# Cross-attention loop body of eight units instead of four, with two groups of TensorE products one slot later

## The edit

The loop's body holds eight units and makes 3 trips (units 2 to 25); units 26 to 33 are straight code. TensorE transposes x in slot 5, behind the att products, and ScalarE takes it out in slot 6. The second half of q.Wk is made in slot 10 in place of 9 and taken out in slot 11 in place of 10. What is computed is the same.

```diff
-            with eng.Fori(0, NU // 4 - 1) as i:
-                for u0 in range(2, 6):
+            with eng.Fori(0, NU // 8 - 1) as i:
+                for u0 in range(2, 10):
                     for c in range(NC):
-                        slot(i, u0, c)
-            for u0 in range(NU - 2, NU + 2):
+                        slot(i * 2, u0, c)
+            for u0 in range(NU - 6, NU + 2):
...
 # ScalarE
-                if next_q(u0) and c == 5:
+                if next_q(u0) and c == 6:
                     take_xT(i + (u0 + 2) // 4)
...
 # ScalarE and VectorE
-                if next_qk(u0) and c in (8, 10):
-                    take_qk(i + (u0 + 1) // 4, qk_half(u0), c // 2 - 4, (ps_x, ps_y))
+                if next_qk(u0) and c in (8, 11):
+                    take_qk(i + (u0 + 1) // 4, qk_half(u0), c // 11, (ps_x, ps_y))
...
 # TensorE
-                if next_q(u0) and c == 4:
-                    pe.wait_ge(rinv_ready, i * 4 + (u0 - 1))
-                    transpose_x(i + (u0 + 2) // 4)
                 if finished(u0) and c == 5:
...
                     last.then_inc(att_ps, 1)
+                if next_q(u0) and c == 5:
+                    pe.wait_ge(rinv_ready, i * 4 + (u0 - 1))
+                    transpose_x(i + (u0 + 2) // 4)
...
-                if next_qk(u0) and c in (7, 9):
+                if next_qk(u0) and c in (7, 10):
                     k = u0 // 4 + u0 % 4 // 3
-                    if c == 9:
+                    if c == 10:
                         pe.wait_ge(qk_ready, i * 8 + (8 * k + 4 * qk_half(u0) + 2))
...
-                    make_qk(qk_half(u0), c // 2 - 3, (ps_x, ps_y))
+                    make_qk(qk_half(u0), c // 10, (ps_x, ps_y))
```

## The program it belongs to

```python
def _L0_xattn_ref(x, context, Wq, Wk, Wv, Wo):
    q = (x @ Wq).reshape(B, L, H, DH).transpose(0, 2, 1, 3)
    k = (context @ Wk).reshape(B, R, H, DH).transpose(0, 2, 1, 3)
    v = (context @ Wv).reshape(B, R, H, DH).transpose(0, 2, 1, 3)
    scores = jnp.einsum('bhld,bhrd->bhlr', q, k) * SCALE
    attn = jax.nn.softmax(scores, axis=-1)
    out = jnp.einsum('bhlr,bhrd->bhld', attn, v)
    out = out.transpose(0, 2, 1, 3).reshape(B, L, INNER)
    return out @ Wo
x = x + _L0_xattn_ref(_layernorm(x, axis=-1), ctx_1024, Wq, Wk, Wv, Wo)
x = x + self_attention(_layernorm(x))
x = x + experts(_layernorm(x))
```

## Where the time went without the edit

| | before |
|---|---|
| time, median of 3 runs | 1707.35 us (1706.93 to 1707.8) |
| the profiled execution: its own time, and its span | 1708.84 us, 1707.0 us |
| TensorE matmul (PE) | 1638.3 us busy, 96% of the span |
| TensorE weight load (PEld) | 1295.4 us, 76% |
| VectorE (DVE) | 1202.1 us, 70% |
| ScalarE (ACT) | 987.8 us, 58% |
| GpSimd (POOL) | 964.8 us, 57% |
| granted TensorE clock, mean | 0.989 of full speed |

### One profiled run, no edit

One profiled execution on the slowest core, in us unless ns is written; L12 is line 12 of the kernel. 1 busy time (PEld: TensorE's weight loads), 2 busy tenths in 40 slices (PEclk: granted clock), 3 DMA queues, 4 the chain that ended last, 5 costly groups with the idle time before them and its releaser, 6 DMA issues. The chain is left out here.

```text
span 1707.0 us, 27726 instructions
## 1 busy us (share of the span) xinstructions
PE 1638.3 (96%) x8912; PEld 1295.4 (76%) x8912; DVE 1202.1 (70%) x1747; ACT 987.8 (58%) x1671; POOL 964.8 (57%) x622
## 2 busy tenths in 40 slices
PE   5899999999999999999999999999999987999999
PEld 4677777777777777777777787778777764788888
DVE  3767776777677767776777677767777885956555
ACT  3656665666566656666666566656666661444332
POOL 2557565756575656565756575656565763842120
PEclk9999999999999999999999999999999998989999
DMA  5202020202020201010111011111111002001110
GB/s 183 78 10 69 10 69 12 69 10 69 12 64 15 68 9 50 31 56 16 47 32 48 32 47 32 47 34 47 32 47 32 19 1 80 1 19 38 55 37 25
DMA packets 59362, 70.49 MB, mean 41 GB/s; under 512 B 3632, under 2 KB 58304, under 8 KB 59200
## 3 DMA queue, kind: packets, MB, share of 16 engines
q1 hardware_dynamic: 59200, 68.49, 12.8%
HBM read 67.43 MB, written 1.05 MB: 40 GB/s over the span
## 5 line engine op out<-in xcount | busy, mean ns | idle before, releaser
L269 POOL TENSOR_TENSOR pT_lo<-pex,pT_hi 128x512 fp32r<-128x512 f32 (+1 forms) x416 | 592.6, 1435 | 211.6 <-ACT pT_hi L335 210.1
L329 ACT ACTIVATE sT<-ps_s 128x512 f32<-128x512 f32 (+1 forms) x416 | 248.0, 596 | 473.9 <-DVE smax L466 382.4
L553 PE MATMUL ps_s<-qk_hi,ctxT_hi 128*128 128x512 f32 (+1 forms) x832 | 341.4, 410 | 15.7 <-issue 8.8
L466 DVE TENSOR_TENSOR smax<-ps_s,smax 128x512 f32<-128x512 f32 (+1 forms) x352 | 241.5, 686 | 162.4 <-PE ps_s L553 161.8
L435 DVE TENSOR_TENSOR acc<-acc,pex 128x512 f32<-128x512 f32 (+1 forms) x352 | 347.7, 988 | 0.0
L567 PE MATMUL ps_o<-pT_hi,ctx_hi 128*128 128x512 f32 (+1 forms) x832 | 334.2, 402 | 4.6 <-POOL pT_lo L269 3.5
L567 PE MATMUL ps_o<-pT_lo,ctx_hi 128*128 128x512 f32 (+1 forms) x832 | 329.9, 396 | 0.0
L553 PE MATMUL ps_s<-qk_lo,ctxT_hi 128*128 128x512 f32 (+1 forms) x832 | 329.7, 396 | 0.0
L553 PE MATMUL ps_s<-qk_hi,ctxT_lo 128*128 128x512 f32 (+1 forms) x832 | 328.6, 395 | 0.0
L567 PE MATMUL ps_o<-pT_hi,ctx_lo 128*128 128x512 f32 (+1 forms) x832 | 327.7, 394 | 0.0
L455 DVE TENSOR_TENSOR pex<-sT,ps_m 128x512 f32<-128x512 f32 (+1 forms) x416 | 277.6, 674 | 16.3 <-PE ps_m L592 15.9
(11 more groups left out here) (160 smaller groups left out, 1898.5 us busy)
## 6 DMA issues: line engine op xcount, KB each, us to landing
ctx_raw<-in_ctx_dram SPq DMA_DIRECT2D x64, 384.0 KB, 3.8
ctxT_raw<-in_ctxT_dram SPq DMA_DIRECT2D x48, 384.0 KB, 4.0
w_raw<-in_experts_dram SPq DMA_DIRECT2D x10, 768.0 KB, 4.7
ctxT_raw<-in_ctxT_dram SPq DMA_DIRECT2D x16, 449.0 KB, 3.5
ctx_raw<-in_ctx_dram SPq DMA_DIRECT2D x16, 65.0 KB
wq<-in_Wq_dram SPq DMA_DIRECT2D x1, 1024.0 KB, 5.3
wkT<-in_WkT_dram SPq DMA_DIRECT2D x1, 1024.0 KB, 7.8
wv<-in_Wv_dram SPq DMA_DIRECT2D x1, 1024.0 KB, 7.3
```

The source lines that it names most:

```text
L269: pool.tensor_tensor(pT_lo[0:w, m0 % NH_, :], pex[0:w, m0 % NP_, :], pT_hi[0:w, m0 % NH_, :].bitcast(F32), ALU.subtract).then_inc(lo_done, 1)
L329: act.activation(sT[0:w, c, :], ps_s[0:w, BANK[c], :], ACT.Copy).then_inc(s_ready, 1)
L466: dve.tensor_tensor(smax[0:w, :], ps_s[0:w, BANK[c], :], before, ALU.max).then_inc(max_done, 1)
L553: last = pe.matmul(ps_s[0:w, BANK[c], :], a[:, t, keys(c)], b[:, u0 % 2, t, u0 // 2 % 2, :], start=t == 0 and k == 0, stop=t == KT - 1 and ...
```

## Timing with the edit

Change in run time: -0.61%.

The changed kernel takes 1696.12 us (median of 4 runs, 1695.47 to 1697.43) where the kernel before takes 1707.14 us in the runs of the same comparison: a ratio of 0.9939, with a 95% interval of 0.9925 to 0.9953. That is 11.0 us less.

The account below looks back on a forecast made before the run. TensorE was taken to bound the cross attention between 50 and 1400 us. Terms of 6 + 6 + 2.5 us, about 14.5 to 15 us, off 1707.35 us gave 1692.5 us; no range of times was given.

Parts of the forecast that it names:

- The steps between loop trips: TensorE, cross-attention loop: six steps of about 1.5 us; four go with three trips for seven, gaining about 6 us.
- The strongest case against it: Step cost follows body code, and both moved groups wait as long at next use: about 1708 us; no chance given.
- The transposing of x: TensorE: the 0.93 us wait for reciprocals in 7 units, 6.5 us, goes behind the att products; 6 us counted.
- The margin at the product q = x.Wq (`make_q`): ScalarE has x out at 289.95 us, `make_q` starts at 290.16 us: just in time, 0.5 us left for misses.
- The second half of q.Wk: TensorE, slot 10: of 14 waits, 4.9 us, about half returns at the next unit's scores; 2.5 us gain stays.

## Afterwards

### Why the prediction was right, and which of its terms was wrong

The prediction was 1692.5 us; the kernel took 1696.12 us. The direction was right, with 11.0 us gained of 14.8 us forecast. Of its three terms two were right in mechanism, one of them a quarter too small, and the third had the wrong sign.

**The ruling cause.** TensorE bounds the cross attention, and two stalls of its own stream, the step between loop trips and the wait of the transposing of x for the reciprocals, were taken out without coming back. Moving x behind the att products alone makes the kernel 8.1 us faster (1699.09 us), eight units in the loop's body alone 6.3 us (1700.85 us), both together 14.3 us (1692.88 us). Against that stands the move of the second half of q.Wk: alone it makes the kernel 8.0 us slower (1715.13 us), and in the whole change it takes back 3.2 us by the medians. Counted from unit 2 to the last unit of the cross attention, where executions differ less, the three parts alone measure -8.2, -6.3 and +5.4 us in this order, and the move of q.Wk takes back 4.1 us of the whole change.

**The steps between loop trips: about 6 us forecast, 6.3 us measured.** Four of six boundaries went, and each was worth 1.5 to 2.0 us: the units across them shrank from between 44.1 and 44.6 us to 42.6 us. The forecast read this from the distance of two matmul starts (1.89 us at a boundary where 0.23 us is usual). The strongest case against it, that a boundary costs in proportion to the body, does not occur: a boundary of the eight-unit body costs 1.25 to 1.8 us of idle time over the kernels that have one, where one of the four-unit body costs 1.2 to 1.7 us. The Trainium skill, "Advanced Engine Details and Errata", section "Control Flow Timing", gives about 0.1 us for a compare and branch; the boundary measured here, 1.2 to 1.8 us of idle time on TensorE, is over ten times that, and by the page's figure the four boundaries would have been an estimated 0.4 us. So the branch alone doesn't make up the boundary; what a loop costs TensorE is read at its boundary in the trace.

**The transposing of x: 6 us forecast, 8.1 us measured.** The forecast was that TensorE would no longer wait for the reciprocals, since behind the att products they are long done. That wait left TensorE's stream and came back nowhere. The margin at the product q = x.Wq (`make_q`), which uses the transposed x next, was forecast as just enough; it is 0.3 us in the changed trace, and no wait stands there. The term was too small because it took the idle time from the view of waits (0.93 us) and deducted 0.5 us for misses. Each unit got 1.18 us shorter: two starts lay 1.32 us apart where 0.23 us is usual, so 1.1 us were lost, and the view counts only from the modelled end of the matmul before. The Trainium skill, "Perfetto Trace Analysis", section "Tensor Engine Instruction (MATMUL, LD_WEIGHTS)", says that the profiler estimates the end of a matmul; this trace is in keeping with it, with 0.93 us shown for about 1.1 us lost.

**The second half of q.Wk: a gain of 2.5 us forecast, a loss measured.** This is the step that failed. The prediction saw that the result would be needed two slots later, by its count the distance that had made its products wait before, and then let half of the 4.9 us of waits come back. (Counted alike, from making to next use, it is three slots, 10 to the next unit's 0, against two, 7 to 9.) There was no row for that half. What came back was more than the whole: the 14 waits show 6.6 us, and the 14 units that hold them take 595.2 us in all where they took 590.6 us before. The reason is ScalarE's order: it has to take the products out of PSUM before VectorE can form the low part that the scores need. Its taking was moved too, and in slot 11 it stands behind the copy, the exponential and the rounding of a chunk whose maximum is not there yet, so the low part is ready 0.5 us after TensorE has reached the next unit's scores (219.79 against 219.29 us in one unit). With ScalarE's taking left at the end of slot 10 and all else as in the change, those 14 waits are gone, the 14 units take 585.2 us, and the kernel takes 1687.19 us. With the move of q.Wk alone, done so, on the kernel before, it takes 1699.86 us, 8.1 us less, where the change's own version is 8.0 us slower. So the products were rightly moved, and ScalarE's taking should have stayed.

**What makes the total look better than its parts.** The forecast was too low on x by 2.1 us and too high on q.Wk by 5.7 to 6.6 us (2.5 us of gain forecast, 3.2 to 4.1 us of loss measured in the whole change). That the first hid part of the second, so that the total came within 3.6 us, was luck.

**A better version.** With ScalarE's taking in slot 10 and no loop at all, the kernel takes 1683.3 to 1683.8 us, 24 us under the kernel before. Straight code for all units was not slower anywhere: from unit 2 on each unit is as long as in the loop, within 0.1 us, or shorter.

### What to carry to other kernels

When a product is moved to a later slot, follow it to its next reader along every engine that handles it, in each engine's own order: the distance that counts is from the end of the taker's queue to the reader, and moving the taker along with the maker can cost more than the wait that is removed. Read what a stall on TensorE is worth from the distance between starts, not from the idle time shown. And when an expected remainder ("half comes back") has no row behind it, reckon with the whole wait on both sides.

### What the runs showed of the hardware that was not expected

**One code, two lengths.** All kernels here share the code behind the cross attention, and one kernel was run twice under two names. Up to the last unit of the cross attention its two traces agree to 0.16 us (1352.78 and 1352.62 us); the rest took 329.1 us in one and 322.9 us in the other. The busy time by stretch (span, PE, PEld, DVE, ACT, POOL, granted clock, DMA share, GB/s), in the first:

```profile
1352.00:1380.00 28.00, 25.46 (x133) 17.47 (x131) 24.29 (x40) 19.97 (x32) 22.13 (x15) 1.00 0.00 1
1380.00:1420.00 40.00, 29.54 (x164) 19.39 (x166) 20.41 (x34) 4.92 (x7) 14.38 (x15) 0.74 0.29 85
```

and in the second:

```profile
1352.00:1380.00 28.00, 25.32 (x132) 17.37 (x130) 24.24 (x41) 19.97 (x32) 22.13 (x15) 1.00 0.00 1
1380.00:1420.00 40.00, 29.07 (x180) 17.93 (x181) 25.46 (x39) 4.93 (x7) 16.32 (x16) 0.91 0.31 85
```

In this stretch TensorE is busy only about 29 of 40 us, behind a stretch at full clock (1.00), and the mean granted clock is 0.74 in one execution and 0.91 in the other. A mean between the two levels (1.2 and 2.4 GHz) says that part of the stretch ran at the lower one. How much of the 6.2 us this makes up was not separated. The runs of one kernel here lie 1 to 9 us apart, so differences of a few us were also read in the cross attention alone.

**Code arrives at a boundary.** Between the last matmul of a trip and the first of the next, the profile's view of the transfers shows one or two packets of an instruction queue, at all six boundaries before and at both that are left. In the kernel before, 261.54 to 263.43 us:

```profile
q14 instruction: 1, 0.01, 1.0%
```

and in the changed kernel, 433.17 to 434.82 us:

```profile
q14 instruction: 2, 0.02, 5.4%
```

From 260 to 264 us of the changed kernel, where units 5 and 6 now follow each other, there is none. Such packets also go in straight code (44 up to 1350 us), where TensorE has no such wait. The stall of 1.2 to 1.8 us may be a wait for this code; no run here shows that it is.

**The same wait is longer in the loop.** A unit with the moved half takes 42.51 to 42.60 us in the loop and 42.26 to 42.30 us in straight code, with the same operations in the same order; in the old slots a wait is 0.31 to 0.39 us long in the loop and 0.2 us without. In the loop the counts waited for depend on the trip; that this is the cause was not tried and stays open.

**A slower engine, and no cost seen.** VectorE's busy time rose from 1202.1 to 1224.9 us although it does the same work: the sum L435 took 1055 ns on average where it took 988 ns. Single ones, such as the one of 1.62 us in slot 11, run beside work on GpSimd. The Trainium skill, "SBUF — State Buffer", section "SBUF: two separate sides", says that VectorE and GpSimd share a port pair that one of them holds for a whole instruction, also when a VectorE operation reads two tensors from SBUF, as this one does, against a GpSimd operation that reads SBUF; the 1.62 us beside 0.68 us usual agree, but no run here took GpSimd away to show it. The kernel got faster all the same: behind that sum VectorE still idles 0.88 us for ScalarE, and with ScalarE's taking in slot 10 it is done 0.5 us before TensorE needs it.
